# First keys of layer 0 projected in fp32 as their inputs land; the opening's order changed

## The edit

The loads of KV and QA change places, QA being the first item to be split. The first keys are projected by plain float32 matmuls straight from the landed weights and context chunks, one chunk after the other for both units, with the turning of the first four rows of x after the second chunk; the split of KV moves behind the rotation of the first queries. The lists of ScalarE, VectorE and GpSimd in the opening are put in another order. In the first iteration of the loop the rotation of the next head's first unit comes ahead of that head's second projection (heads 0 to 2), and for head 2 the products PV come ahead of the second unit's add. TensorE's wait for all three weight items ahead of the loop is dropped for layer 0, with one wait in its place ahead of the first values.

```diff
--- before.py
+++ after.py
@@ -40,7 +40,7 @@
         self.name, self.iters, self.heads, self.shared_kv, self.rope = name, iters, 4, True, True
         self.v_cols, self.v_units = HD, 2
         self.first = [("K", 0, 0), ("K", 0, 1), ("Q", 0, 0), ("Q", 0, 1)]
-        self.early = ["KV", "QA", "QB"]
+        self.early = ["QA", "KV", "QB"]
         self.items = ["QA", "KV", "O0", "QB", "O1"]
         self.ring_base, self.soft_base, self.item_base = ring_base, soft_base, item_base
         self.loop_ring, self.loop_item = ring_base + 4, item_base + len(self.early)
@@ -74,23 +74,24 @@
         head = s[0] + m[0] + late + low + e[0]
         start = head + q[0] + s[1] + m[1] + n[0] + d[0]
         ends = e[1] + n[1]
+        rotated = a[0] + e[1] + n[1] + h[0]
         if j == 0:
             if opening:
-                return start + ends + q[1] + d[1] + a[0] + own[0] + h[0] + a[1] + h[1] + item["QA"] + end
+                return start + rotated + q[1] + d[1] + own[0] + a[1] + h[1] + item["QA"] + end
             return (item["O1"] + start + pv1[0] + pv1[1] + ends + q[1] + d[1] + a[0] + pv1[2] + pv1[3] + h[0] + a[1]
                     + o1[0] + added(o1[0:1]) + h[1] + o1[1] + added(o1[1:2]) + o1[2] + o1[3] + item["QA"] + end)
         if j == 1:
             if opening:
-                return start + ends + q[1] + d[1] + a[0] + own[1] + h[0] + a[1] + h[1] + item["KV"] + end
+                return start + rotated + q[1] + d[1] + own[1] + a[1] + h[1] + item["KV"] + end
             return (item["KV"] + start + w[0] + w[1] + ends + q[1] + d[1] + a[0] + o1[4] + added(o1[4:5]) + h[0]
                     + a[1] + o1[5] + added(o1[5:6]) + h[1] + o1[6] + o1[7] + end)
         if j == 2:
             pv = tagged("PV", 0, 4)
             if opening:
-                before, between = w[0] + w[1] + ends, pv[0] + pv[1]
+                before = w[0] + w[1] + rotated + q[1] + d[1] + pv[0] + pv[1] + pv[2] + pv[3] + a[1]
             else:
-                before, between = pv[0] + pv[1] + ends, []
-            return (item["O0"] + start + before + q[1] + d[1] + between + a[0] + pv[2] + pv[3] + h[0] + a[1]
+                before = pv[0] + pv[1] + ends + q[1] + d[1] + a[0] + pv[2] + pv[3] + h[0] + a[1]
+            return (item["O0"] + start + before
                     + o0[0] + added(o0[0:1]) + h[1] + o0[1] + added(o0[1:2]) + o0[2] + o0[3] + end)
         if closing:
             return (head + o0[4] + o0[5] + s[1] + m[1] + n[0] + added(o0[4:6]) + ends + o0[6] + o0[7] + added(o0[6:8])
@@ -642,12 +643,13 @@
             for h in range(2):
                 sp.dma_start(xs[:, 4 * h:4 * h + 4, :], x[4 * h:4 * h + 4].rearrange("b t d -> t b d")).then_inc(x_in[h], 16)
                 if h == 0:
-                    load(0)
+                    load(1)
                     for c in range(C):
                         sp.dma_start(ctx_raw[c], ctx_t[c * 128:(c + 1) * 128, :]).then_inc(ctx_in[c], 16)
-                    load(1)
+                    load(0)
             load(2)
 
+            sp.wait_ge(ring_filled, 2)
             sp.wait_ge(ctx_ready, C)
             sp.dma_start(neg[:], mask0.rearrange("b q k -> q b k")).then_inc(mask_in, 16)
             sp.dma_start(bcol[:], b12).then_inc(small_in, 16)
@@ -808,27 +810,27 @@
                     act.wait_ge(ring_filled, read)
                 high(W[name][0][:], n + 1, SLOT[n], 16 * loads(n))
 
-            early(L0, "KV")
             roots(0, 0)
             context_high(0)
             rows_high(0, (0, 1))
             context_high(1)
             rows_high(0, (2, 3))
+            early(L0, "QA")
             context_high(2)
             context_high(3)
-            early(L0, "QA")
+            act.wait_ge(ctx_ready, 2)
+            evacuate(L0, None, L0.first[0])
             roots(0, 1)
-            evacuate(L0, None, L0.first[0])
             evacuate(L0, None, L0.first[1])
-            rows_high(0, range(4, 5))
             rope_high(L0, None, L0.first[0])
-            rows_high(0, range(5, B))
+            evacuate(L0, None, L0.first[2])
+            rows_high(0, range(4, B))
             rope_high(L0, None, L0.first[1])
-            evacuate(L0, None, L0.first[2])
+            rope_high(L0, None, L0.first[2])
+            early(L0, "KV")
+            evacuate(L0, None, L0.first[3])
+            rope_high(L0, None, L0.first[3])
             early(L0, "QB")
-            evacuate(L0, None, L0.first[3])
-            rope_high(L0, None, L0.first[2])
-            rope_high(L0, None, L0.first[3])
             attention(L0)
 
 
@@ -1002,9 +1004,6 @@
                 w = weights_of(layer, kind, j)
                 src = xT if kind == "Q" else cT
                 for c in range(C):
-                    if layer is L0 and i is None and unit == layer.first[0]:
-
-                        pe.wait_ge(ctx_ready, c + 1)
                     for k, (a, b) in enumerate(PARTS):
                         mm = pe.matmul(bank[:], w[a][:, c, :], src[b][:, c, u * HALF:(u + 1) * HALF],
                                        start=(c == 0 and k == 0), stop=(c == C - 1 and k == 2))
@@ -1159,6 +1158,23 @@
                         mm = pe.transpose(bank[:, c * 128:(c + 1) * 128], src[:, c * 128:(c + 1) * 128], ident[:])
                     mm.then_inc(y_turned, 1)
 
+            def whole_keys():
+
+                n = layer_item("KV")
+                w = raw[SLOT[n]][:, 0:HALF].rearrange("p (c d) -> p c d", c=C)
+                pe.wait_ge(raw_in[SLOT[n]], 16 * loads(n))
+                for c in range(C):
+                    pe.wait_ge(ctx_in[c], 16)
+                    for u in range(2):
+                        mm = pe.matmul(ring[u][:], w[:, c, :], ctx_raw[c][:, u * HALF:(u + 1) * HALF], start=(c == 0), stop=(c == C - 1))
+                        if c == C - 1:
+                            mm.then_inc(ring_filled, 1)
+                    if c == 1:
+                        turn_rows(0, range(4))
+
+            def layer_item(name):
+                return L0.item_base + L0.early.index(name)
+
             def first_keys(layer):
 
                 pe.wait_ge(w_ready, layer.item_base + layer.early.index(item_of(layer, "K", 0)) + 1)
@@ -1167,8 +1183,7 @@
 
             def attention(layer):
                 if layer is L0:
-                    turn_rows(0, range(4))
-                    first_keys(layer)
+                    whole_keys()
                     for u in range(2):
 
                         pe.wait_ge(y_lo, 4 * (u + 1))
@@ -1189,8 +1204,8 @@
                     pe.wait_ge(y_lo, 3 * B)
                     project(layer, None, layer.opening[7])
 
-                pe.wait_ge(w_ready, layer.loop_item)
                 if layer is L1:
+                    pe.wait_ge(w_ready, layer.loop_item)
                     pe.wait_ge(ring_freed, layer.loop_ring)
 
                 def quarters_ready(i):
@@ -1205,6 +1220,9 @@
                     kind, j, _ = unit
                     if layer is L0:
 
+                        if kind == "V" and j == 1:
+                            pe.wait_ge(ctx_ready, C)
+                            pe.wait_ge(w_ready, layer_item("KV") + 1)
                         if kind == "K":
                             pe.wait_ge(w_ready, layer.item(i, "KV"))
                         elif kind == "Q" and j == 0:
@@ -1659,29 +1677,32 @@
             lower(0, 2)
             lower(0, 3)
             context_low(2)
-            context_low(3)
             dve.wait_ge(x_in[1], 16)
             for b in range(4, B):
                 stats_of(b)
             variance(1)
+            context_low(3)
             roots(0, 1)
             for b in range(4, B):
                 row(0, b)
 
             dve.wait_ge(small_in, 32)
-            for unit in L0.first[:2]:
-                rope_cos(L0, None, unit)
+            rope_cos(L0, None, L0.first[0])
+            rope_cos(L0, None, L0.first[1])
+            rope_add(L0, None, L0.first[0])
+            rope_add(L0, None, L0.first[1])
             lower(0, 4)
-            rope_add(L0, None, L0.first[0])
+            lower(0, 5)
             rope_low(L0, None, L0.first[0])
-            for b in range(5, B):
-                lower(0, b)
-            rope_add(L0, None, L0.first[1])
+            rope_cos(L0, None, L0.first[2])
+            lower(0, 6)
+            lower(0, 7)
             rope_low(L0, None, L0.first[1])
-            for unit in L0.first[2:]:
-                rope_cos(L0, None, unit)
-                rope_add(L0, None, unit)
-                rope_low(L0, None, unit)
+            rope_add(L0, None, L0.first[2])
+            rope_low(L0, None, L0.first[2])
+            rope_cos(L0, None, L0.first[3])
+            rope_add(L0, None, L0.first[3])
+            rope_low(L0, None, L0.first[3])
             dve.wait_ge(mask_in, 16)
             dve.tensor_scalar(neg[:], neg[:], 0.0, MASKED, ALU.is_equal, ALU.mult).then_inc(neg_ready, 1)
             dve.wait_ge(neg_ready, 2)
@@ -1946,15 +1967,14 @@
```

(13 more changed lines are left out.)

## The computation

```python
q = (query @ wq).reshape(bs, s, 32, 128).transpose(0, 2, 1, 3)   # query = layernorm(x)
k = (key @ wk).reshape(bs, s, 8, 128).transpose(0, 2, 1, 3)      # key = value = ctx
v = (value @ wv).reshape(bs, s, 8, 128).transpose(0, 2, 1, 3)
q = _rope(q)
k = _rope(k)
scores = jnp.einsum('bhgqd,bhkd->bhgqk', qg, k) / scale
w = jax.nn.softmax(masked, axis=-1)
out = jnp.einsum('bhgqk,bhkd->bhgqd', w, v)
x = x + out.reshape(bs, s, 4096) @ wo
```

## Baseline

| what | before |
|---|---|
| median of three runs | 1628.98 us |
| the profiled execution | 1626.64 us, span 1624.8 us |
| busy: TensorE matmul, VectorE, ScalarE, GpSimd | 97%, 71%, 51%, 39% of the span |
| TensorE busy in 0 to 10, 10 to 16, 16 to 22 and 22 to 28 us | 0, 3.35, 3.60 and 6.00 us |
| TensorE busy in 28 to 34, 34 to 40 and 40 to 46 us | 2.12, 3.37 and 4.45 us |
| granted TensorE clock in those three | 0.87, 0.78 and 0.50 of full speed |

### One profiled run, no edit

How to read it: one execution, slowest core, us unless ns; L and a number is a source line. 1 busy time by engine, 2 the same in 40 slices (tenths; PEclk the granted TensorE clock), 3 DMA queues, 4 the chain that set the end, 5 groups by cost and what they waited for, 6 DMA issues and landing times.

```text
span 1624.8 us, 26308 instructions
## 1 busy us (share of the span) xinstructions
PE 1570.5 (97%) x8793; PEld 1345.8 (83%) x8793; DVE 1147.3 (71%) x1992; ACT 834.3 (51%) x2156; POOL 638.1 (39%) x427
## 2 busy tenths in 40 slices
PE   4899999999999998998999999999999999999998
PEld 3788888888888886887888988888888888888884
DVE  7778787887878788896565556555665566656676
ACT  5656565666657554434444544454445344534454
POOL 3434444444435335554333333333424242424222
PEclk9999999999999999999999999999999999999999
DMA  5101010110101002001101010101010111111101
GB/s 185 50 27 40 26 43 35 39 39 26 39 26 52 26 14 72 33 14 64 56 28 55 27 55 27 55 29 53 29 53 29 53 33 50 41 41 42 39 1 52
DMA packets 27001, 68.89 MB, mean 42 GB/s; under 512 B 4210, under 2 KB 9780, under 8 KB 26964
## 3 DMA queue, kind: packets, MB, share of 16 engines
q1 hardware_dynamic: 26676, 68.22, 12.6%
q10 hardware_dynamic: 288, 0.20, 0.0%
HBM read 66.31 MB, written 2.10 MB: 42 GB/s over the span
## 4 chain that ended last, share of the span: by engine, by line
PE 56%; DVE 2%; issue 1%; ACT 1%; DVEq 0%; ACTq 0%
PE ring L1009 21%; PE ring L1036 11%; PE ring L1024 10%; PE scores L1064 2%; PE ring L1112 2%; PE turned L1092 2%; PE ring L1285 1%; PE scores L1066 1%; PE ring L1114 1%; PE scores L1268 1%; PE ring L1268 1%; PE turned L1268 1%; PE ring L1309 0%; PE ring L1316 0%; DVE xT_lo L1427 0%
## 5 line engine op out<-in xcount | busy, mean ns | idle before, releaser
L756 ACT ACTIVATE probs<-probs,nmax 128x128 f32<-128x128 f32 x512 | 199.5, 391 | 340.8 <-DVE nmax L1568 340.8
L1036 PE MATMUL ring<-wO_hi,PVO 128*128 128x512 f32 x1024 | 331.6, 397 | 0.5 <-issue 0.5
L1909 POOL TENSOR_TENSOR probs<-probs,rsum 128x512 f32<-128x512 f32 x128 | 133.1, 1040 | 473.0 <-DVE rsum L1578 431.1
L1036 PEld LDWEIGHTS ring<-wO_hi,PVO 128*128 128x128 f32 x1024 | 192.4, 188 | 48.3 <-issue 0.6
L1584 DVE TENSOR_TENSOR xs<-ring,xs 128x512 f32<-128x512 f32 x256 | 171.6, 685 | 67.1 <-PE ring L1036 65.2
L1036 PE MATMUL ring<-wO_lo,PVO 128*128 128x512 f32 x512 | 202.3, 395 | 0.0
L1904 POOL TENSOR_TENSOR rot<-rot,table 128x512 f32<-128x512 f32 x80 | 104.1, 1306 | 116.9 <-ACT rot L730 116.0
L1024 PE MATMUL ring<-wKV_hi,cT_hi 128*128 128x256 f32 x512 | 146.1, 285 | 0.0
L1024 PE MATMUL ring<-wKV_lo,cT_hi 128*128 128x256 f32 x512 | 142.2, 278 | 0.0
L1024 PE MATMUL ring<-wKV_hi,cT_lo 128*128 128x256 f32 x512 | 141.9, 277 | 0.0
L1064 PE MATMUL scores<-KT,QT_hi 128*128 128x256 f32 x512 | 128.5, 328 | 11.8 <-DVE QT_lo L1537 8.4
(11 more groups left out here) (262 smaller groups left out, 4138.8 us busy)
## 6 DMA issues: line engine op xcount, KB each, us to landing
raw<-in_stream SPq DMA_DIRECT2D x111, 512.0 KB, 3.3
xs<-in_x SPq DMA_DIRECT2D x2, 1024.0 KB, 9.0
table<-in_position_bias SPq DMA_DIRECT2D x32, 64.0 KB, 1.8
out<-xs SPq DMA_DIRECT2D x8, 256.0 KB, 2.1
rot<-in_ctx_t SPq DMA_DIRECT2D x1, 512.0 KB, 7.4
prod<-in_ctx_t SPq DMA_DIRECT2D x1, 512.0 KB, 8.2
neg<-in_ctx_t SPq DMA_DIRECT2D x1, 512.0 KB, 8.7
raw<-in_ctx_t SPq DMA_DIRECT2D x1, 512.0 KB, 9.4
```

What stands on the lines that cost most here:

```text
L756: ins = act.activation(p, p, ACT.Exp, bias=nmax[:, u, t:t + 1], accum_out=ssum[:, u, t:t + 1])
L1036: mm = pe.matmul(bank[:], OT[a][:, h, b * S:(b + 1) * S], W["O"][e][:, h * D:(h + 1) * D], start=(h == 0 and k == 0), stop=(h == 1 and k = ...
L1909: pool.tensor_tensor(p, p, rsum[:, u, :].rearrange("p (b a) -> p b a", a=1).to_broadcast([128, 4, S]), ALU.mult).then_inc(p_ready, 1)
```

## A guess before measuring

TensorE is busy without a gap from about 80 us, so the change could only bring that state forward. Gains of 2.5 + 2.0 + 2.0, about 6.5 us, gave 1622.5 us, range 1617 to 1627.5.

## On the chip

The edit hardly moved the run time (+0.15%).

The kernel with the change takes 1633.08 us, the median of 20 runs (1630.58 to 1635.03), beside 1630.88 us for the kernel before in 20 runs: ratio 1.0015, 95% interval 1.0009 to 1.0022. It is slower by about 2.4 us (0.0015 x 1631). The two profiled executions differ by more, 1632.35 against 1626.64 us; that one of before is faster than any of those 20, so differences of whole spans are not read from this pair.

What follows compares the result with a forecast made beforehand.

Steps and rivals of the forecast that it cites:

- The first scores "come about 2 to 3 us sooner": Opening, TensorE: the first scores, after a 4.18 us wait at 41.55 us, come sooner; 2.5 us of the sum.
- a delay of "some 2 us" of the second queries: Opening, TensorE: the second queries, at 33.04 us before the change, were to start some 2 us later.
- The keys' price: Opening, TensorE: float32 keys as sixteen records of 0.45 us, about 7.1 us, done near 18.5 us.
- The statistics of x's second half "will start hardly earlier": Opening, VectorE: it keeps all its work, so these statistics, at 20.81 us before, start hardly earlier.
- The order behind it: Opening, ScalarE: first queries' bank copied ahead of the last rows' high parts; second queries some 2 us later.
- The way to the other side: Opening: postponed KV and QB splits delay second queries' rotation, second scores 5 us late, end near 1630 us; slower: 0.06.
- The two later waits ahead of scores: Loop's first iteration, TensorE: earlier rotation removes waits of 1.98 and about 2.2 us; 2.0 us each in the sum.

## Looking back

### Why the prediction was wrong

It forecast 1622.5 us (1617 to 1627.5), 6.5 us to be won in three terms. Measured were 1633.08 us, against 1630.88 before beside it: slower by about 2.4 us (ratio 1.0015, 1.0009 to 1.0022), on the other side of no change, though inside the 0.2% to which it gave a chance of 0.24.

- **The main cause.** The loop started later: VectorE's first mask (the first scores plus the mask) came at 49.56 us instead of 44.82. In VectorE's list it stands behind the rotation of the second queries, and from it to the first output projection (the first product with wO, from which TensorE has no gap) the two kernels take 37.95 and 37.91 us. The second queries' projection started 5.67 us later (38.71 against 33.04 us); it waits for the low part of x's last rows, and the earlier keys are not on the way to it. With the float32 keys kept, the second half's rows put back ahead of the first queries' copies, and KV's split put behind the second queries' rotation, the first mask came at 46.69 us and the kernel ran as fast as before (ratio 1.0000, 0.9991 to 1.0010). The float32 keys put alone into the kernel before moved the first mask to 48.48 us and made the kernel slower (1.0023, 1.0014 to 1.0032); there a further 2.2 us were lost behind the mask, where the first two heads took 14.8 us each from one's first mask to the next's, at granted clocks of 0.85 and 0.93, instead of 13.93 and 13.49 us at 0.95 and 1.00. Over the seven changed kernels the time goes closely with the first output projection: from the earliest (83.79 us, ratio 0.9992) to the latest (88.58 us, 1.0023) are 4.8 us there and 0.0031 x 1630, or 5.1 us, of time.
- **The first scores "come about 2 to 3 us sooner": this is the step that failed.** This was the first term of the sum, 2.5 us. It took the first scores as the point that sets the loop's start, and a delay of "some 2 us" of the second queries as harmless beside them. The delay was 5.67 us. The first scores, behind the second queries in TensorE's list, came 2.45 us later; and what set the pace was the mask behind the second queries' rotation.
- **The keys' price: in part right, and off the path.** Keys done near 18.5 us and first queries begun near 21 were expected; measured were 20.55 and 22.40. The price, taken from float32 matmuls at the end of the kernel (0.45 us a record, two records to a product), held from 14.35 us on, 0.43 us; the six records before that took 5.0 us, some 0.83 us each. What was overlooked is what the slow records stood in front of: the turning of x's first rows, from 12.65 to 15.20 us. With the rows turned after the first context chunk instead (13.06 us) the first mask came at 48.24 us; two traces with the rows turned after the second chunk had it at 49.56 and 48.69, so the gain is not clear of their scatter.
- **The statistics of x's second half "will start hardly earlier".** They started 2.44 us later (23.25 against 20.81 us; a second trace of each opening has 22.48 and 21.60), behind the later turning, a split of QA now ahead of two context chunks on ScalarE, and one context low part that took 2.57 us instead of 1.22 while GpSimd was splitting QA. By the start of the second half's normalised rows the delay was 3.20 us (27.58 against 24.38), a context low part having moved ahead of them.
- **The order behind it was mis-sized.** The prediction named the first queries' copies ahead of the last rows' high parts on ScalarE. The timeline of after shows it, ScalarE's list:

```profile
32.28 0.63 ACT L740 ACTIVATE KT<-prod 128x512 fp32r<-128x512 f32 x1 [4.49 <-DVE prod L1546]
32.93 0.59 ACT L731 ACTIVATE rot<-ring 64x512 f32<-64x512 f32 x1
33.54 0.59 ACT L732 ACTIVATE rot<-ring 64x512 f32<-64x512 f32 x1
34.15 1.09 ACT L718 ACTIVATE xT_hi<-turned 128x512 fp32r<-128x512 f32 x2
35.12 1.09 ACT L718 ACTIVATE xT_hi<-scores 128x512 fp32r<-128x512 f32 x2
```

The rows (the last two lines, two each), turned in part from 29.29 us on, wait behind the first rotated key and the first queries' copies until 34.15. In the kernel before the first of them was taken at 27.89 us. Putting the old order back brought the second queries 2.40 us forward, but left the time where it was within the intervals (1.0012, 1.0004 to 1.0021), since the split of KV, on ScalarE and on GpSimd, then held up their rotation: their copies waited behind KV's high part until 42.45 us, and their sine came 1.2 us after the copies.
- **The way to the other side was half seen.** It was that the postponed splits of KV and QB would hold up the second queries' rotation, priced at an end near 1630 us. The split of KV was such a limit, 2.25 us of first mask, and it was seen once the rows were in the old order.
- **The two later waits ahead of scores, 2.0 us each, the other two terms of the sum.** They went, and 3.9 us came back elsewhere: with the new first iteration alone in the kernel before, TensorE waited 2.2 us for masks and 1.7 us at three other new places, and the first mask and the first output projection stood 37.93 us apart, as before (37.91): the first two heads were 0.93 us quicker and the third 0.95 slower. The measured effect is a ratio of 0.9992 (0.9982 to 1.0001), or 1.3 us, somewhere between 2.9 us and none, where 4 were forecast. With the old iteration behind the changed opening the ratio was 1.0011 (1.0000 to 1.0021), not to be told from the 1.0015 of the whole. A wait of one engine was taken for a gain without asking what else paces the loop.

What stays open: the first mask's 4.74 us and the 2.4 us measured are not the same size. Part of it is the trace of before. Its execution is one of the quickest (1626.64 us, where the runs of before spread from 1626.49 to 1633.58), and a second trace with the same opening has the first mask at 45.86 us. With float32 keys, rows in the old order and KV's split last, a kernel that ran as fast as before (ratio 1.0000) reached its first output projection at 84.66 us; if before usually does too, which is an estimate, the change lost 2.85 us there and not 4.78. Whether the 1.87 us by which that kernel's first mask trails the one of before (46.69 against 44.82) are more than such scatter is not shown.

### What to carry to other kernels

A long wait of the busiest engine is no measure of a gain: follow the lists of the engines behind it to the point at which the steady loop really starts (here VectorE's first mask, behind the last rotated queries), and price a reordering by what it does to that point. Work that is finished sooner pays only if its reader was waiting for it; the float32 keys ended 4 us sooner, and beside a reader with a second input that came later they left a gap and a lower clock. When lists of several engines are reordered together, undo them in pairs, for the second limit may show only when the first is gone. And before a difference of 1 us between two traces is read as an effect, compare two traces of kernels that share that part: here they differed by as much.

### What the runs showed of the hardware

**Matmuls at the start ran at half pace while the granted clock was shown as full.** Line view of after for the float32 keys (ns min/median/max, first and last start), and windows:

```profile
L1169 PE MATMUL ring<-rot,raw x4: 1061/1061/1193, 9.4 to 12.0; 128*128 128x512 f32 x4
...
L1169 PE MATMUL ring<-neg,raw x4: 592/592/595, 16.9 to 18.2; 128*128 128x512 f32 x4
```

```profile
9.30:12.00 2.70, 2.65 (x3) 1.18 (x4) 2.39 (x7) 1.15 (x2) 0.00 (x0) 1.00 1.02 411
12.00:14.30 2.30, 2.30 (x4) 1.01 (x3) 0.92 (x1) 0.00 (x0) 0.00 (x0) 1.00 1.03 403
...
14.35:15.20 0.85, 0.85 (x3) 0.33 (x2) 0.00 (x0) 0.00 (x0) 0.00 (x0) 1.00 1.05 388
...
17.00:20.50 3.50, 3.50 (x10) 1.28 (x8) 3.18 (x5) 3.50 (x5) 0.63 (x1) 1.00 0.00 0
```

The four records of the first chunk start 0.87 us apart ((12.0 - 9.4) / 3), those of the third 0.43 ((18.2 - 16.9) / 3), and the granted clock is given as 1.00 in both stretches. The first record came after 9.35 us without a matmul. The loads are not the reason: from 14.35 to 15.20 us the records start 0.43 us apart with the DMA engines as busy (1.05) as in the slow stretch. It is not float32 alone either: in the kernel before with the new iteration alone, fp32r matmuls of the first keys start 0.43 us apart at 17.31 us, with 1.00 shown, and 0.23 apart later. The Trainium skill, page "TensorE: Matmul & The Clock Gate", section "Seeing it yourself", warns that the clock's trace events have been observed to be unreliable; the trace agrees here, with 1.00 shown beside steps of 0.87 us. Later in the opening the shown clock and the steps fit each other: 0.50 and 0.43 us for an fp32r matmul of 512 columns (second queries), 1.00 and 0.23. The same page, section "Wait — 56ns, not 53.3ns?", gives 426.7 ns at the lower level and 215.7 at the higher for 512 columns; the trace agrees at the lower, and its 0.23 us at the higher are some 7% more.

**A VectorE pass took twice its time beside GpSimd.** Timeline of after, VectorE and GpSimd:

```profile
20.77 2.57 DVE L1663 TENSOR_TENSOR cT_lo<-neg,cT_hi 128x1024 fp32r<-128x1024 f32 x1 [0.44 <-ACT cT_hi L804]
...
19.87 2.38 POOL L1919 TENSOR_TENSOR wQA_lo<-raw,wQA_hi 128x1024 fp32r<-128x1024 f32 x1 [19.42 <-ACT wQA_hi L702]
...
26.24 1.22 DVE L1663 TENSOR_TENSOR cT_lo<-raw,cT_hi 128x1024 fp32r<-128x1024 f32 x1
```

The same operation of 128 x 1024, the low part of a context chunk, took 2.57 us while GpSimd split QA, and 1.22 us when GpSimd was idle. The long one ended at 23.34 us, 1.09 us behind the end of GpSimd's split (22.25), as if it had stood still until then. The Trainium skill, page "Advanced Engine Details and Errata", section "Mode Summary", says that VectorE's second SBUF port is shared with GpSimd and that GpSimd's instructions and VectorE's two-port ones block each other; these two rows agree. Not every VectorE pass is lengthened: the statistics of four rows took 2.47 us beside GpSimd's split of QA in the kernel before, and 2.47 with GpSimd idle in the changed opening with the old iteration. In the kernel before it was the add of the first queries' rotation that took 2.85 us, beside QB's split; in after, without a split beside it, it took 0.69. So the place of a GpSimd split in the opening also decides which VectorE pass it lengthens.
